# Second pass of a graph kernel: two accumulators in one PSUM bank, and two VectorE operands read from the bank left free

## The chip, the cores and the metric

One core of a Trainium2 chip runs the kernel. The metric is the device time of one execution in microseconds (us). TensorE multiplies matrices, VectorE and ScalarE do elementwise work, GpSimd issues the indirect transfers, SyncE issues the plain ones. SBUF is the working memory, PSUM (eight banks) holds what TensorE writes. Before the change the kernel takes 11120.27 us (median of 3 runs, 11118.35 to 11120.43).

## The reference, cut to what matters

The program applies four graph layers to 12500 nodes of 128 features, over 200000 edges sorted by target node. The change is in layer 1, where each edge takes the sender's row (32 scalars, 32 vectors of 3), weights from a small network of the edge's length, and the unit direction `Y1`, and the messages are summed at the receiver:

```python
m0 = w[:, 0] * ss
m1 = w[:, 1][:, :, None] * ss[:, :, None] * Y1[:, None, :]
m2 = w[:, 2][:, :, None] * vv
m3 = w[:, 3] * (jnp.einsum('emc,ec->em', vv, Y1) / SQ3)
mid_s = jnp.concatenate([m0, m3], axis=1)
mid_v = jnp.concatenate([m1, m2], axis=1)
msg_s = jax.ops.segment_sum(mid_s, receivers, num_segments=num_nodes)
msg_v = jax.ops.segment_sum(mid_v, receivers, num_segments=num_nodes)
```

## The kernel before

The edges are laid out in 196 groups of 8 tiles of 128 edges; four groups (`IG`) make one iteration of a loop, 49 iterations (`ITS`) a pass. There are five passes over the edges, numbered by their table: pass 0 (layer 0), pass 1 (layer 1, the "second pass" of the change), pass 2 (layer 2, which writes rows instead of reading them), passes 3 and 4 (layer 3). Between passes come stages over the nodes.

**Pass 1, by engine.** GpSimd issues 8 indirect gathers per group (L596), one per tile: each fetches 128 sender rows from HBM into `ring`, by a column of indices in `IDX`, which lies in SBUF. The ring has room for four groups: before group g it waits for `msg_ok[0]`, that is for the messages of group g-4, and every second group for `idx_in`, the load of indices by SyncE (L404). GpSimd does nothing else in the pass.

VectorE does, per group: `select` (L957), a comparison that makes eight 128 x 80 matrices of zeros and ones, from a row of numbers (`IOB`, in SBUF, in this pass alone; `iota_p`, in PSUM bank 7, in passes 0, 3 and 4) and the relative targets `DREL` (SBUF); then for each half group s the eight operations of `messages1` (L1149 to L1161), on 4 tiles at a time. Of these L1149 multiplies rows of the ring by the directions `y` (`ybuf`, SBUF), L1158 multiplies `scal` by `y`; L1153 and L1156 add two SBUF arrays of 128 values per partition; L1151, L1154, L1160 and L1161 take the weights `w4` from PSUM. Between the halves comes `accumulate` for the group before (L973, L975), which adds two PSUM results into `A1` and `A0`. `messages1` starts when all 8 gathers of the group have landed (`rows_in`).

TensorE does, per group: the two hidden layers of the edge network (L1538, L1543), its weights with their bias (L1555, L1546) into banks 2 and 3, and `sums1` (L1567): 32 matmuls of messages with the selection, 16 for each of two accumulators `a`, which lie in banks 4 + 2a + j%2, so 4 and 5 for a = 0, and 6 and 7 for a = 1. ScalarE does the two activations (L711, L714). SyncE loads the directions of half an iteration (two groups) into `ybuf[:, h]` after the messages that read it an iteration earlier (`y_in`), and each iteration writes a block of zeros to HBM for pass 2.

Each engine runs its own instructions in their written order; semaphores are the only tie between them. Each semaphore starts with credits (`msg_ok[0]` with 8, `aggs[1]` with 4), so a wait for a count that includes the credits can refer to work some groups back.

Of the kernel before, what the change touches and what calls it, by code (L numbers as in the profile page):

```python
# [4 lines left out]
P = 128  # L5
# [7 lines left out]
GT = 8  # L13
IG = 4
IT = GT * IG
# [3 lines left out]
W = 80  # L19
# [42 lines left out]
def gnn_kernel(nc, x, src, dst, srcl, dstl, etype, eweight, radii, evec, rbf, resident, early, out):  # L62
# [16 lines left out]
    ALU = mybir.AluOpType  # L79
# [18 lines left out]
    with ctx:  # L98
        def sb(name, shape, dt=fp32):
            return ctx.enter_context(nc.sbuf_tensor(name, shape, dt))  # L100

        def sem(name):
            return ctx.enter_context(nc.semaphore(name))
# [10 lines left out]
        IOB = sb("IOB", [P, 128], bf16)  # L114
# [9 lines left out]
        BANK = [ctx.enter_context(nc.psum_tensor(f"BANK{b}", [P, 512], fp32)) for b in range(8)]  # L124

        iota_p = BANK[7][:, 0:P]
        ew_p = BANK[7][:, P:P + IT]
        wanted = BANK[7][:, 0:P]

        def res(name, rows=P):  # L130
            a, b = RES_AT[name]
            return R[0:rows, a:b]

        def work(at, n, rows=P):
            return WORK[0:rows, at:at + n]

        def early_w(name, rows=P):
# [5 lines left out]
        sel = work(4096, 2 * GT * W).rearrange("p (s t w) -> p s t w", s=2, t=GT)  # L143
        oh = work(5376, GT * 114).bitcast(bf16).rearrange("p (t n) -> p t n", t=GT)
        msg1 = work(5376, 2048).rearrange("p (s t f) -> p s t f", s=2, t=4)
# [5 lines left out]
        ybuf = work(9472, 96).rearrange("p (h t c) -> p h t c", h=2, c=3)  # L151
# [95 lines left out]
        rad_in, clip_ok, square_ok, exp_ok, emb_ok, emb_out = (  # L247
            sem(n) for n in ("rad_in", "clip_ok", "square_ok", "exp_ok", "emb_ok", "emb_out"))
        emb_in = sem("emb_in")
        y_in = [sem(f"y_in{h}") for h in range(2)]  # L250
        h1_mm, h1_ok, h2_mm, h2_ok, w_mm = (sem(n) for n in ("h1_mm", "h1_ok", "h2_mm", "h2_ok", "w_mm"))
        s_wsel, s_t, s_scal, s_u = (sem(n) for n in ("s_wsel", "s_t", "s_scal", "s_u"))
# [13 lines left out]
        msg_ok = [sem(f"msg_ok{p}") for p in range(2)]  # L266
# [39 lines left out]
        def apart(eng):  # L306


            eng.sem_inc(carried, 1)

        def stored(k, s):

            tables = sum(UNITS // 2 + (s == (j + 1) % 2) for j in range(1, k))
            return 1 + (16 * (NB // 2 + tables) if k else 0)
# [464 lines left out]
        def _(v):  # L779
# [166 lines left out]
            def group_tiles(array, i, j):  # L946
                return array[:, ds(GT * (4 * i + j), GT)]

            def select(p, i, j, g, i_all=None):

                if p == 1:
                    v.wait_ge(aggs[p], 2 * g + 2)
                else:
                    v.wait_ge(aggs[p], g + 3)
                at = sel[:, j % 2]
                numbers = IOB if p == 1 else iota_p
                eq = v.tensor_tensor(at, numbers[:, 0:W].unsqueeze(1).to_broadcast([P, GT, W]),  # L957
                                     group_tiles(DREL, i, j).unsqueeze(2).to_broadcast([P, GT, W]), ALU.is_equal)
                if p == 0:
                    eq.then_inc(s_wsel, 1)  # L960
                    v.wait_ge(s_wsel, g + 1)
                    v.wait_ge(ew_ok, i_all + 1)
                    eq = v.tensor_tensor(at, at, ew_p[:, GT * j:GT * j + GT].unsqueeze(2).to_broadcast([P, GT, W]), ALU.mult)
                eq.then_inc(sel_ready[p], 1)

            def accumulate(p, i, j, g):

                start = v.value_load(ADDR[0:1, ds(4 * i + j, 1)], min_val=0, max_val=ADDR_MAX)
                v.wait_ge(aggs[p], 2 * g + 6 if p == 1 else g + 5)
                v.wait_ge(acc_done[p], g + 2)  # L970
                if p == 1:
                    part = A1[:, ds(start, W)]
                    v.tensor_tensor(part, part, BANK[6 + j % 2][:, 0:W], ALU.add)  # L973
                part = A0[:, ds(start, W)]
                v.tensor_tensor(part, part, BANK[4 + j % 2][:, 0:W], ALU.add).then_inc(acc_done[p], 1)  # L975

            def move_windows(p, r):

                v.wait_ge(sel_ready[p], GROUPS * (r + 1))
                v.tensor_scalar(DREL[:, :], DREL[:, :], float(W), None, ALU.subtract).then_inc(moved[p], 1)  # L980
                v.tensor_scalar(ADDR[:, :], ADDR[:, :], float(W), float(ADDR_MAX), ALU.add, ALU.min).then_inc(moved[p], 1)
# [155 lines left out]
            def messages1(i, j, s, m):  # L1137
                h, t0 = j // 2, GT * (j % 2) + 4 * s
                w4 = BANK[2 + s][:, :].rearrange("p (t k m) -> p t k m", t=4, k=4)
                rows = ring[:, j, 4 * s:4 * s + 4, :]  # L1140
                sc = rows[:, :, 0:32]
                scal, ubuf = scals[:, s], ubufs[:, s]
                vv = rows[:, :, 32:128].rearrange("p t (c m) -> p t c m", c=3)
                M = msg1[:, s]
                m1 = M[:, :, 64:160].rearrange("p t (c m) -> p t c m", c=3)
                m2 = M[:, :, 160:256].rearrange("p t (c m) -> p t c m", c=3)
                y = ybuf[:, h, t0:t0 + 4, :].unsqueeze(3).to_broadcast([P, 4, 3, 32])
                v.wait_ge(aggs[1], m + 3)
                v.tensor_tensor(m2, vv, y, ALU.mult).then_inc(s_t, 1)  # L1149
                v.wait_ge(w_mm, m + 2)  # L1150
                v.tensor_tensor(scal, w4[:, :, 1], sc, ALU.mult).then_inc(s_scal, 1)  # L1151
                v.wait_ge(s_t, m + 1)
                v.tensor_tensor(ubuf, m2[:, :, 0], m2[:, :, 1], ALU.add).then_inc(s_u, 1)  # L1153
                v.tensor_tensor(M[:, :, 0:32], w4[:, :, 0], sc, ALU.mult)  # L1154
                v.wait_ge(s_u, 2 * m + 1)
                v.tensor_tensor(ubuf, ubuf, m2[:, :, 2], ALU.add).then_inc(s_u, 1)  # L1156
                v.wait_ge(s_scal, m + 1)
                v.tensor_tensor(m1, scal.unsqueeze(2).to_broadcast([P, 4, 3, 32]), y, ALU.mult)  # L1158
                v.wait_ge(s_u, 2 * m + 2)
                v.tensor_tensor(M[:, :, 32:64], w4[:, :, 3], ubuf, ALU.mult)  # L1160
                v.tensor_tensor(m2, vv, w4[:, :, 2].unsqueeze(2).to_broadcast([P, 4, 3, 32]), ALU.mult).then_inc(msg_ok[0], 1)  # L1161

            for s in range(2):
                v.wait_ge(row_out[s], stored(2, s))
            v.memset(emb[64:128, :], 0.0).then_inc(emb_pad, 1)
            v.wait_ge(s_zero0[1], 1)
            v.wait_ge(s_zero1, 1)
            with v.Fori(0, nr) as r:
                v.wait_ge(moved[1], 2 * r + 1)
                apart(v)  # L1170
                def turn1(i, is_first):
                    n = r * ITS + i
                    for j in range(IG):
                        g = 4 * n + j
                        if j % 2 == 0:
                            v.wait_ge(y_in[j // 2], 16 * (n + 1))
                        select(1, i, j, g)
                        v.wait_ge(rows_in[1][j], 16 * GT * (n + 1))
                        messages1(i, j, 0, 2 * g)
                        if j or not is_first:  # L1180
                            accumulate(1, i, j - 1, g - 1)
                        messages1(i, j, 1, 2 * g + 1)

                turn1(0, True)
                with v.Fori(0, ITS - 1) as i:
                    turn1(i + 1, False)
                accumulate(1, ITS - 1, IG - 1, (r + 1) * GROUPS - 1)
                move_windows(1, r)
# [233 lines left out]
        def _(pe):  # L1422
            mm = nc.tensor.matmul
# [135 lines left out]
            def sums1(j, g, s):  # L1559
                m = 2 * g + s  # L1560
                if s == 0:
                    pe.wait_ge(sel_ready[1], g + 1)
                    pe.wait_ge(acc_done[1], g + 1)
                pe.wait_ge(msg_ok[0], m + 9)
                for a in range(2):
                    for t in range(4):
                        last = mm(BANK[4 + 2 * a + j % 2][:, 0:W], msg1[:, s, t, 128 * a:128 * a + 128],  # L1567
                                  sel[:, j % 2, 4 * s + t, :], start=(s == 0 and t == 0), stop=(s == 1 and t == 3))
                last.then_inc(aggs[1], 1)

            pe.wait_ge(emb_pad, 1)
# [213 lines left out]
```

## Time and profile before

| what | value |
|---|---|
| median of 3 runs | 11120.27 us |
| the profiled execution, its own time | 11130.6 us |
| its span | 11128.7 us |
| mean granted TensorE clock (share of full) | 0.707 |
| TensorE matmul busy | 7339.6 us (66%) |
| GpSimd busy | 7588.8 us (68%) |
| VectorE busy | 4777.9 us (43%) |
| ScalarE busy | 1489.7 us (13%) |

Busy shares are means over stages with different limits. On GpSimd an indirect transfer counts as busy for as long as the engine works at issuing it, about a microsecond; its data lands later. An idle time "<-issue" is one in which the engine waited for nothing that the profile shows. The profile tells the operands of an instruction by their memory: BANK is PSUM, and WORK, A, DREL, IOB, IDX and R are in SBUF.

### The profile page before, as it was taken

What the parts mean: (1) busy time and instruction counts of PE and PEld (TensorE: products, weight loads), DVE (VectorE), ACT (ScalarE), POOL (GpSimd) and SP (SyncE); (2) the same over time, 40 slices, a digit from 0 to 9 for tenths busy, and PEclk for the clock granted to TensorE, in tenths of its full rate; (3) what the DMA queues carried; (4) which work ended last, traced back from release to release, by engine and by line L of the source; (5) the groups of instructions that cost most, each with busy time, mean ns of one, the idle gap of its engine ahead of it and who ended that gap; (6) DMA issues with size and microseconds to landing.
All of it is one profiled execution on the core that took longest, in us unless ns stands there. A gap on an engine that the chain in (4) does not pass through costs nothing.

```text
span 11128.7 us, 143998 instructions
## 1 busy us (share of the span) xinstructions
PE 7339.6 (66%) x41494; PEld 6019.5 (54%) x41494; DVE 4777.9 (43%) x10878; ACT 1489.7 (13%) x2477; POOL 7588.8 (68%) x7855
## 2 busy tenths in 40 slices
PE   6888888878888888788888884244444443333334
PEld 3555555567777777677777773244444433333333
DVE  5555555565555556444444545433333341110112
ACT  3111111121111112322222221100000000000000
POOL 0777777757777775577766661577777757777775
PEclk9666666679988898999999997555555555555555
DMA  6222222233333332555555552222222222222222
GB/s 239 62 62 62 61 61 62 62 73 76 73 76 76 76 75 59 170 175 176 175 175 179 177 180 86 60 53 53 53 53 53 53 57 53 53 53 53 53 53 63
DMA packets 676580, 991.42 MB, mean 89 GB/s; under 512 B 276236, under 2 KB 483916, under 8 KB 676270
## 3 DMA queue, kind: packets, MB, share of 16 engines
q0 software_dynamic: 251008, 515.91, 17.4%
q1 hardware_dynamic: 425344, 473.35, 14.7%
q10 hardware_dynamic: 144, 1.32, 0.0%
q14 instruction: 64, 0.52, 0.0%
q8 instruction: 20, 0.33, 0.0%
HBM read 749.61 MB, written 240.34 MB: 89 GB/s over the span
## 4 chain that ended last, share of the span: by engine, by line
POOL 49%; issue 20%; PE 16%; DVE 8%; DMA 4%; DVEq 1%; POOLq 1%; ACT 1%; ACTq 0%; SPq 0%
POOL WORK L596 47%; PE BANK L1637 6%; PE BANK L1493 2%; DVE WORK L1262 2%; PE BANK L1625 2%; POOL cells L556 2%; DMA WORK<-tab,IDX 2%; DVE A L1220 1%; PE BANK L1615 1%; DMA cells<-WORK,IDX 1%; PE BANK L1607 1%; PE BANK L1447 1%; PE BANK L1448 1%; PE BANK L1462 1%; DMA tab<-WORK 0%
## 5 line engine op out<-in xcount | busy, mean ns | idle before, releaser
L596 POOL DMA_INDIRECT WORK<-tab,IDX x6272 | 5993.9, 956 | 2311.7 <-issue 2224.5
L1493 PE MATMUL BANK<-WORK 128*128 128x80 f32 x9408 | 2066.3, 410 | 2474.1 <-DMA WORK<-tab,IDX 2473.7
L1493 PEld LDWEIGHTS BANK<-WORK 128*128 128x128 f32 x9408 | 1954.1, 316 | 2709.9 <-issue 2223.0
L556 POOL DMA_INDIRECT cells<-WORK,IDX x1568 | 1537.4, 980 | 687.0 <-issue 464.1
L975 DVE TENSOR_TENSOR A<-A,BANK 128x80 f32 x784 | 185.6, 237 | 2664.0 <-PE BANK L1493 2556.0
L1567 PEld LDWEIGHTS BANK<-WORK 128*128 128x128 f32 x6272 | 837.8, 210 | 500.1 <-DVE WORK L1161 350.8
L1567 PE MATMUL BANK<-WORK 128*128 128x80 f32 x6272 | 842.2, 293 | 272.1 <-DVE WORK L1161 272.1
L1637 PE MATMUL BANK<-A,WORK 128*128 128x129 f32 x4800 | 716.4, 312 | 276.9 <-DVE WORK L1262 276.9
L1637 PEld LDWEIGHTS BANK<-A,WORK 128*128 128x128 f32 x4800 | 681.1, 226 | 293.8 <-issue 209.4
L1546 PE MATMUL BANK<-B2S,ONES 128*128 128x128 bf16 x3136 | 707.2, 226 | 0.0
L1615 PEld LDWEIGHTS BANK<-R,A 128*128 128x128 f32 x3136 | 513.7, 194 | 212.5 <-issue 197.6
L1555 PE MATMUL BANK<-R,WORK 128*128 128x128 f32 x3136 | 619.6, 322 | 0.0
L1462 PE MATMUL BANK<-WORK,ONES 128*128 128x500 bf16 (+4 forms) x2156 | 564.8, 440 | 0.0
L1615 PE MATMUL BANK<-R,A 128*128 128x128 f32 x3136 | 550.3, 298 | 0.0
L1555 PEld LDWEIGHTS BANK<-R,WORK 128*128 128x128 f32 x3136 | 524.8, 210 | 22.7 <-issue 1.1
L1625 PE MATMUL BANK<-A 80*128 80x128 f32 x3136 | 453.5, 289 | 120.0 <-DVE A L1220 119.9
L1149 DVE TENSOR_TENSOR WORK<-WORK 128x384 f32<-128x384 f32 x392 | 218.8, 558 | 694.9 <-DMA WORK<-tab,IDX 689.9
L957 DVE TENSOR_TENSOR WORK<-BANK,DREL 128x640 f32<-128x640 f32 x588 | 475.5, 816 | 27.1 <-issue 26.3
L1625 PEld LDWEIGHTS BANK<-A 80*128 80x128 f32 x3136 | 391.2, 196 | 157.6 <-DVE WORK L1293 79.4
L725 ACT ACTIVATE A<-BANK,R 128x512 f32<-128x512 f32 x392 | 269.4, 687 | 1411.4 <-PE BANK L1607 1411.4
L1462 PEld LDWEIGHTS BANK<-WORK,ONES 128*128 128x128 bf16 x2156 | 289.3, 140 | 288.2 <-issue 233.6
L1607 PE MATMUL BANK<-A,CW 128*128 128x512 f32 x784 | 419.4, 618 | 20.9 <-DMA A<-tab 20.8
(215 smaller groups left out, 8650.2 us busy)
## 6 DMA issues: line engine op xcount, KB each, us to landing
A<-cells SPq DMA_DIRECT2D x160, 975.0 KB
WORK<-tab,IDX POOLq DMA_INDIRECT x6272, 2.5
A<-in_rbf SPq DMA_DIRECT2D x196, 512.0 KB
tab<-WORK SPq DMA_DIRECT2D x100, 512.0 KB, 2.6
cells<-WORK SPq DMA_DIRECT2D x50, 780.0 KB, 6.2
A<-drow_d SPq DMA_DIRECT2D x196, 160.0 KB
tab<-WORK SPq DMA_DIRECT2D x100, 256.0 KB, 2.3
cells<-WORK,IDX POOLq DMA_INDIRECT x1568
```

The costliest lines, as they stand in the source:

```text
L556: pool.indirect_dma_start(cells, bass.IndirectOffsetOnAxis(IDX[:, j // 2, c:c + 1], 0), ring2[:, j, t, :], None).then_inc(rows_out[j], 16)
L596: pool.indirect_dma_start(ring[:, j, t, :], None, tabs[p], bass.IndirectOffsetOnAxis(IDX[:, j // 2, c:c + 1], 0))\
L957: eq = v.tensor_tensor(at, numbers[:, 0:W].unsqueeze(1).to_broadcast([P, GT, W]), group_tiles(DREL, i, j).unsqueeze(2).to_broadcast([P, GT ...
L1462: return mm(bank[:, NB * (lo - at):NB * (hi - at)], ONES[:, :], blocks[:, t, :].unsqueeze(1).to_broadcast([P, hi - lo, NB]), start=start, ...
L1493: last = mm(BANK[4 + j % 2][:, 0:W], ring[:, j, t, :], sel[:, j % 2, t, :], start=(t == 0), stop=(t == GT - 1))
L1546: return mm(to, ONES[:, :], B2S[:, k, :], start=False, stop=True)
L1555: mm(to, h2[:, 128 * t:128 * t + 128], res("w2p")[:, 128 * s:128 * s + 128], start=True, stop=False)
L1567: last = mm(BANK[4 + 2 * a + j % 2][:, 0:W], msg1[:, s, t, 128 * a:128 * a + 128], sel[:, j % 2, 4 * s + t, :], start=(s == 0 and t == 0), ...
L1607: mm(BANK[s][:, :], CW[:, :], rbf_t[:, j % 2, 512 * s:512 * s + 512], start=True, stop=True).then_inc(c_mm, 1)
L1615: mm(to, hs2[:, s, 128 * t:128 * t + 128], res("w2t"), start=True, stop=False)
L1625: last = mm(BANK[4 + s][:, 128 * t:128 * t + 128], pick[0:W, j % 2, 128 * (4 * s + t):128 * (4 * s + t + 1)], twin[0:W, j % 2, :], start=T ...
L1637: last = mm(to, match[s][:, 3 * (b - b0) + c, :], cellb[:, k, 3 * b + c, 0:FEAT + 1], start=(c == 0), stop=(c == 2))
```

## The change

Both accumulators of a group move into one bank: a = 0 in columns 0 to 79 and a = 1 in columns 128 to 207 of bank 4 + j%2. Only the first matmul of the bank has the start flag and only the last the stop flag. That leaves banks 6 and 7 unused in the pass. Bank 7 then holds `iota_p`, copied once ahead of the pass, which `select` reads in place of `IOB`, and `y_p`, a copy of the directions, which L1149 and L1158 read in place of `ybuf`. The copy is made on VectorE, one per two groups, of 48 values per partition, after a wait for the messages that read the old values and ahead of a wait for its own end (`y_kept`).

```diff
+        y_p = BANK[7][:, P:P + 3 * IT].rearrange("p (h t c) -> p h t c", h=2, c=3)
...
-                numbers = IOB if p == 1 else iota_p
-                eq = v.tensor_tensor(at, numbers[:, 0:W].unsqueeze(1).to_broadcast([P, GT, W]),
+                eq = v.tensor_tensor(at, iota_p[:, 0:W].unsqueeze(1).to_broadcast([P, GT, W]),
...
-                    v.tensor_tensor(part, part, BANK[6 + j % 2][:, 0:W], ALU.add)
+                    v.tensor_tensor(part, part, BANK[4 + j % 2][:, P:P + W], ALU.add)
...
-                y = ybuf[:, h, t0:t0 + 4, :].unsqueeze(3).to_broadcast([P, 4, 3, 32])
+                y = y_p[:, h, t0:t0 + 4, :].unsqueeze(3).to_broadcast([P, 4, 3, 32])
...
+            step(v.tensor_copy(iota_p, IOB[:, :]))
...
                             v.wait_ge(y_in[j // 2], 16 * (n + 1))
+                            v.wait_ge(msg_ok[0], 8 * n + 4 * (j // 2) + 4)
+                            v.tensor_copy(y_p[:, j // 2], ybuf[:, j // 2]).then_inc(y_kept, 1)
+                            v.wait_ge(y_kept, 2 * n + j // 2 + 1)
...
-                        last = mm(BANK[4 + 2 * a + j % 2][:, 0:W], msg1[:, s, t, 128 * a:128 * a + 128],
-                                  sel[:, j % 2, 4 * s + t, :], start=(s == 0 and t == 0), stop=(s == 1 and t == 3))
+                        last = mm(BANK[4 + j % 2][:, P * a:P * a + W], msg1[:, s, t, 128 * a:128 * a + 128],
+                                  sel[:, j % 2, 4 * s + t, :], start=(s == 0 and t == 0 and a == 0),
+                                  stop=(s == 1 and t == 3 and a == 1))
```

## Rows read from the trace of the kernel before

**Rows 1.** The page, section 1: span, and busy time by engine.

```profile
span 11128.7 us, 143998 instructions
...
PE 7339.6 (66%) x41494; PEld 6019.5 (54%) x41494; DVE 4777.9 (43%) x10878; ACT 1489.7 (13%) x2477; POOL 7588.8 (68%) x7855
```

**Rows 2.** The page, section 4: the chain that ended last, by engine and line.

```profile
POOL 49%; issue 20%; PE 16%; DVE 8%; DMA 4%; DVEq 1%; POOLq 1%; ACT 1%; ACTq 0%; SPq 0%
POOL WORK L596 47%; PE BANK L1637 6%; PE BANK L1493 2%; DVE WORK L1262 2%; PE BANK L1625 2%; POOL cells L556 2%; DMA WORK<-tab,IDX 2%; DVE A L1220 1%; PE BANK L1615 1%; DMA cells<-WORK,IDX 1%; PE BANK L1607 1%; PE BANK L1447 1%; PE BANK L1448 1%; PE BANK L1462 1%; DMA tab<-WORK 0%
```

**Rows 3.** Windows: passes 0, 1, 3 (length, busy per engine, clock, DMA, GB/s).

```profile
277.00:2246.00 1969.00, 1615.19 (x6448) 1038.89 (x6447) 1053.33 (x1806) 298.68 (x487) 1491.46 (x1568) 0.67 0.24 62
2356.00:4379.00 2023.00, 1747.66 (x11760) 1487.28 (x11760) 1184.21 (x3725) 332.31 (x441) 1532.96 (x1568) 0.90 0.31 75
...
7041.00:8993.00 1952.00, 857.15 (x4688) 808.04 (x4688) 644.18 (x977) 0.00 (x0) 1475.47 (x1564) 0.50 0.21 53
```

**Rows 4.** Waits in pass 1: total us, times, longest.

```profile
DVE WORK L1149 <- DMA WORK<-tab,IDX: 689.9, 190, 11.2
...
POOL WORK L596 <- issue: 469.6, 1541, 0.3
...
POOL WORK L596 <- DMA IDX<-in_src: 63.0, 27, 55.1
```

**Rows 5.** Source line L596, in pass 1, then in pass 3 (min/median/max ns).

```profile
L596 POOL DMA_INDIRECT WORK<-tab,IDX x1568: 940/944/1561, 2355.6 to 4365.6; - x196
...
L596 POOL DMA_INDIRECT WORK<-tab,IDX x1567: 940/944/963, 7040.9 to 8995.6; - x196
```

**Rows 6.** Groups by line in pass 1: busy us, mean ns, idle before.

```profile
L596 POOL DMA_INDIRECT WORK<-tab,IDX x1568 | 1533.4, 978 | 532.7 <-issue 469.6 <-DMA IDX<-in_src 63.0
L1567 PE MATMUL BANK<-WORK 128*128 128x80 f32 x6272 | 842.2, 293 | 272.1 <-DVE WORK L1161 272.1
...
L1149 DVE TENSOR_TENSOR WORK<-WORK 128x384 f32<-128x384 f32 x392 | 218.8, 558 | 694.9 <-DMA WORK<-tab,IDX 689.9 <-PE BANK L1567 4.8 <-issue 0.2
L1158 DVE TENSOR_TENSOR WORK<-WORK 128x384 f32<-128x384 f32 x392 | 217.0, 553 | 0.0
L1161 DVE TENSOR_TENSOR WORK<-WORK,BANK 128x384 f32<-128x384 f32 x392 | 213.9, 546 | 0.0
...
L957 DVE TENSOR_TENSOR WORK<-IOB,DREL 128x640 f32<-128x640 bf16 x196 | 161.1, 822 | 4.6 <-DMA WORK<-y_d 4.6
...
L1156 DVE TENSOR_TENSOR WORK<-WORK 128x128 f32<-128x128 f32 x392 | 111.9, 285 | 0.0
```

**Rows 7.** Timeline of pass 1: start us, duration us, engine, line.

```profile
2999.29 0.82 DVE L957 TENSOR_TENSOR WORK<-IOB,DREL 128x640 f32<-128x640 bf16 x1
...
2999.83 1.09 POOL L596 DMA_INDIRECT WORK<-tab,IDX  x1 [0.30 <-issue]
...
3004.63 0.54 DVE L1161 TENSOR_TENSOR WORK<-WORK,BANK 128x384 f32<-128x384 f32 x1
...
3004.97 0.94 POOL L596 DMA_INDIRECT WORK<-tab,IDX  x1 [0.30 <-issue]
...
3035.14 0.56 DVE L1158 TENSOR_TENSOR WORK<-WORK 128x384 f32<-128x384 f32 x1
3035.18 1.33 POOL L596 DMA_INDIRECT WORK<-tab,IDX  x1 [0.30 <-issue]
```

**Rows 8.** Groups by line in pass 0, VectorE.

```profile
L957 DVE TENSOR_TENSOR WORK<-BANK,DREL 128x640 f32<-128x640 f32 x195 | 157.8, 809 | 0.0
...
L1020 DVE COPY BANK<-A 128x32 f32 x48 | 9.3, 195 | 14.7 <-issue 14.7
```

**Rows 9.** Groups by line in pass 3.

```profile
L1493 PE MATMUL BANK<-WORK 128*128 128x80 f32 x3120 | 717.6, 425 | 945.9 <-DMA WORK<-tab,IDX 945.9
...
L1060 DVE TENSOR_TENSOR WORK<-BANK,WORK 128x800 bf16<-128x800 f32 (+1 forms) x391 | 414.5, 1102 | 25.4 <-issue 25.4
...
L957 DVE TENSOR_TENSOR WORK<-BANK,DREL 128x640 f32<-128x640 f32 x196 | 159.8, 815 | 0.0
```

More of the change, by code:

```diff
@@ L249, in gnn_kernel @@
         emb_in = sem("emb_in")
+        y_kept = sem("y_kept")
         y_in = [sem(f"y_in{h}") for h in range(2)]
```

## The prediction

> **What bounds the kernel now.** I read the page first. No engine is busy over 68% of the span [rows 1], but the chain that ended last runs through one line for 47% of it: L596, GpSimd issuing gathers, and another 20% is "issue", the short gaps between such instructions [rows 2]. So in the gather passes GpSimd sets the pace, and I went to pass 1, where the change is.
>
> The windows of the passes come next [rows 3]: TensorE is busy 1747.66 us of the 2023 of pass 1 and VectorE 1184.21, so neither fills it, though TensorE comes near. The waits settle it [rows 4]: in pass 1 GpSimd waits for nothing but the gap ahead of each gather (469.6 us over 1541 gaps, 0.30 us each) and 27 times for indices, 63.0 us, of which 55.1 us is the first one, ahead of the pass; the other 26 are 7.9 us, again 0.30 each, so plain gaps. It never waits for messages, which free room in the ring. VectorE, in contrast, waits 689.9 us for gathers to land. Pass 1 is a row of 1568 gathers back to back, and whatever VectorE or TensorE do costs nothing unless it lengthens a gather or makes them late by groups.
>
> Next, L596 by itself [rows 5]. In pass 1 the first gather starts at 2355.6 and the last at 4365.6: 2010.0 us over 1567 intervals, 1.283 us each. In pass 3 it is 1954.7 us, 1.247 us each. The difference is 2010.0 - 1954.7 = 55.3 us. The median gather is 944 ns in both, but the longest is 963 ns in pass 3 and 1561 ns in pass 1, whose mean is 978 ns [rows 6]: 1568 x (978 - 943) ns = 55 us, 943 ns being pass 3's 1475.47 us over 1564 [rows 3]. So the whole excess of pass 1 is in gathers that take longer than 944 ns, and the gaps are the same.
>
> The timeline shows which ones [rows 7]. The comparison L957 starts at 2999.29 with both inputs in SBUF (IOB, DREL); the gather that starts at 2999.83, under it, takes 1.09 us. L1158, both inputs in SBUF, starts at 3035.14, and the gather at 3035.18 takes 1.33 us. L1161, of the same size as L1158 but with one input in PSUM, starts at 3004.63, and the gather under it at 3004.97 takes 0.94 us. The lengthened ones end about 0.8 us after the VectorE instruction does: 2999.29 + 0.82 = 3000.11, gather's end 3000.92; 3035.14 + 0.56 = 3035.70, end 3036.51. A gather that starts while such an instruction reads is held until it is through.
>
> I went through the whole timeline of the pass, 1568 gathers, the first and last as in [rows 5], and counted for each VectorE line the gathers that started under it (within the part of its time in which it still streams: 0.67 us for L957, 0.41 for the 384-wide, 0.13 for the 128-wide ones) and their excess over 944 ns:
> - L1158: 88 gathers, 78 of them longer than 960 ns, 17.95 us of excess
> - L957: 97, all longer, 14.55 us
> - L1149: 78, 70 longer, 14.03 us
> - L1156: 52, 47 longer, 4.39 us; L1153: 21, 18 longer, 1.21 us
> - L1161, L1151, L1154, L1160, with one input in PSUM: 206 gathers, none longer; L973 and L975: 25, none.
>
> The sum is 52.1 of the 55 us. All five lines with excess have two SBUF inputs, and no line with one has any. L957 itself is the test of the change: in pass 0 it reads BANK and DREL and lasts 809 ns [rows 8], 125 gathers start under it, none longer; in pass 3 it lasts 815 ns, and with L1060 (1102 ns, one input in BANK) covers 201 gathers [rows 9], and none there exceeds 963 ns [rows 5].
>
> **The change part by part.**
>
> *L957 reads iota_p (PSUM) and DREL.* Removes 14.55 us. VectorE's own time goes from 822 ns [rows 6] to between 809 and 815 [rows 8, 9]: some 2 us in all, hidden, as VectorE is not on the path.
>
> *L1149 and L1158 read y_p (PSUM).* Both keep one SBUF input, the form of L1161, whose 138 covered gathers were all of normal length. Removes 14.03 + 17.95 = 31.98 us. Duration 546 ns as L1161 in place of 558 and 553 [rows 6]: hidden too.
>
> *What stays.* L1153 and L1156, 285 ns each [rows 6], still read two SBUF arrays: 5.6 us so far. How many gathers they catch depends on the phase between gathers and messages, which shifts when the other delays go. From below it is 0, when they fall between gather starts; from above I take half of their 784 executions, at the 77 ns per gather that they cost now (5.6 us over 73): 392 x 77 ns = 30 us. I take 6, the measured one, since the messages keep starting on the landing of the group's last gather.
>
> *The copy of the directions.* 98 copies of 48 values into PSUM. The nearest is L1020, 128x32 into BANK, 195 ns [rows 8]; with the wait for its own end at most twice that, 98 x 0.39 = 38 us on VectorE. Its cover is the 689.9 us that VectorE waits for gathers [rows 4]. One SBUF input and a PSUM output: nothing in the trace says that it holds a gather, and if each of 98 did for 0.2 us with the chance 0.2/1.25 of being met, it would cost 2 us. Queued behind the new waits are L957 and the messages, and for L957 TensorE's sums. The wait for msg_ok is for messages of an iteration ago, long done; the wait for y_in was there before. If the cover were gone the cost would be 38 us; it takes 4 groups of lag until GpSimd notices.
>
> *The copy of IOB once*: about 0.2 us by L1020, while the first indices are still on their way (55.1 us [rows 4]): nothing.
>
> *One bank for both accumulators.* The same 32 matmuls per group (293 ns each [rows 6]), the same two adds, the same semaphores; no instruction more. TensorE is busy 1747.66/196 = 8.92 us of 10.26 per group, and of about 10.0 after. From below I see no gain on the path; from above the nearest row is the same matmul form at 425 ns, at half the granted clock [rows 9], which I price as a rival.
>
> *Moved work* on the other queues: none; SyncE's and GpSimd's instructions are unchanged. After pass 1 all stages shift earlier by the gain.
>
> Sum: -14.55 - 14.03 - 17.95 + 0.4 (phase) + 0 = -46 us. The profiled execution took 11130.6 us (span 11128.7), 10.3 above the median of 11120.3; the saving is a difference, so the forecast on the median is 11120.3 - 46 = 11074 us.
>
> **A rule against it.** The rows say that a two-input VectorE tensor_tensor holds gathers. The Trainium skill, "SBUF — State Buffer", section "Who interferes with whom", says that such an instruction contends with GpSimd's reads of SBUF, which fits; but the same section says that a probe saw tensor_copy stall DMA and tensor_tensor not, as issuing a DMA needs the write side: by this the change would save nothing (11120). The trace disagrees, with the 310 longer gathers above.
>
> **The rivals.**
> 1. *The excess has another cause* (congestion of indices or landing, correlated with VectorE's work since both follow the gathers), and the change saves nothing: 11120. For it: pass 1 also moves more data, 75 GB/s against 53 [rows 3]. Against it: 206 gathers under equally placed one-SBUF lines without one long. 7%.
> 2. *The small adds catch more.* With the gathers evenly spaced, L1156 and L1153 lock in phase with them: residue 20 to 30 us in place of 6, so a saving of 22 to 32, 11088 to 11098; likeliest 11092. For it: messages start a fixed time after a gather. Against it: that was so before as well. 11%.
> 3. *TensorE takes over* (the slower side). If matmuls of two column ranges of one bank run slower, TensorE becomes the bound of pass 1. Place: L1567; slack is (10.26 - 8.92)/32 = 42 ns per matmul, so it is slower than before from 335 ns on. At 350 ns a group takes 8.92 + 32 x 0.057 = 10.74 us, 196 x 0.48 = +95 us: 11215; at 425 ns 8.92 + 4.22 = 13.14, +565 us. For it: TensorE is 87% busy. Against it: four matmuls in a row went to one bank before, as do eight in passes 0, 3 and 4. 3%.
> 4. *More goes than counted*: all of the 55.3 us, the adds included, and a little at the end of the pass: 11062 to 11065. 6%.
>
> **How the numbers follow.** Forecast (saving 38 to 54, 11066 to 11082): 73%. The range takes in the full excess and some on top (11062) and on the other side most of rival 2 (11094); it leaves out rivals 1 and 3 and little else, some 14%. No change can be told from within 0.2%, 22 us. Faster by over that: 73 + 11 + 6 = 90%; same 7%; slower 3%.
>
> **What would show it.** L596 in pass 1: mean 978 ns falls to 946 to 949, busy 1533 to about 1487, first to last start 2010 to about 1964 us. L957 there reads BANK, DREL at 809 to 816 ns; L1149 and L1158 show BANK and about 546 ns. No gather that starts under these three exceeds 0.96 us; the few longer ones lie under L1156 and L1153 and stay under 1.1 us. L1567 stays at 293 ns, GpSimd's waits stay gaps, passes 0, 2, 3 and 4 keep their lengths. Wrong if gathers under L1149 or L1158 stay long with an input in PSUM, if L596 waits for VectorE, or if L1567 grows past 327 ns.

## The result, and the profile after

The changed kernel takes 11080.42 us, median of 7 runs (11072.83 to 11084.91), beside 11120.05 us for the kernel before (7 runs): 39.6 us less, ratio 0.9965 with a 95% interval of 0.9953 to 0.9976, that is 27 to 52 us less. Forecast were 11074 and 46 us less, range 11062 to 11094.

The page after, span and busy time by engine, and the chain that ended last, by engine and line (L598 is L596 of before, the gather):

```profile
span 11071.5 us, 144293 instructions
...
PE 7321.6 (66%) x41494; PEld 6002.3 (54%) x41494; DVE 4800.1 (43%) x10977; ACT 1489.3 (13%) x2477; POOL 7551.6 (68%) x7855
...
POOL 46%; PE 20%; issue 19%; DVE 7%; DMA 5%; DVEq 1%; POOLq 1%; ACT 0%; ACTq 0%; SPq 0%
POOL WORK L598 44%; PE BANK L1643 6%; PE BANK L1498 5%; DMA WORK<-tab,IDX 4%; POOL cells L558 2%; PE BANK L1631 2%; DVE WORK L1267 2%; PE BANK L1621 1%; PE BANK L1613 1%; DVE A L1225 1%; PE BANK L1452 1%; PE BANK L1453 1%; DMA tab<-WORK 1%; DMA cells<-WORK,IDX 1%; PE BANK L1467 0%
```

Against [rows 1], TensorE's instructions are the same in number, VectorE has 99 more (98 copies of directions, one of the row of numbers), and GpSimd is 37 us less busy. The chain is of the same kind as in [rows 2], though 44% of it is the gather line in place of 47%, and L1498 (L1493 before), the sums of the other gather passes, has 5% in place of 2%; why it went that way more often is open, and it is far more than the 46 us at stake.

Pass 1 after: the source line of the gather in pass 1 and in pass 3 (min/median/max ns, first and last start), the waits of the stretch, and the groups by line:

```profile
L598 POOL DMA_INDIRECT WORK<-tab,IDX x1568: 940/944/1072, 2359.2 to 4323.0; - x196
...
L598 POOL DMA_INDIRECT WORK<-tab,IDX x1568: 940/944/1013, 6983.1 to 8939.3; - x196
...
DVE WORK L1150 <- DMA WORK<-tab,IDX: 568.2, 179, 10.5
POOL WORK L598 <- issue: 474.1, 1556, 0.3
...
POOL WORK L598 <- DMA IDX<-in_src: 58.5, 12, 55.1
DVE WORK L958 <- DVE BANK L1180: 25.1, 93, 0.3
...
L598 POOL DMA_INDIRECT WORK<-tab,IDX x1568 | 1487.2, 948 | 532.6 <-issue 474.1 <-DMA IDX<-in_src 58.5
...
L1572 PE MATMUL BANK<-WORK 128*128 128x80 f32 x6272 | 838.2, 292 | 226.5 <-DVE WORK L1162 226.0
...
L1150 DVE TENSOR_TENSOR WORK<-WORK,BANK 128x384 f32<-128x384 f32 x392 | 215.5, 550 | 576.9 <-DMA WORK<-tab,IDX 568.2 <-PE BANK L1572 8.1
L1159 DVE TENSOR_TENSOR WORK<-WORK,BANK 128x384 f32<-128x384 f32 x392 | 213.5, 545 | 0.0
...
L958 DVE TENSOR_TENSOR WORK<-BANK,DREL 128x640 f32<-128x640 f32 x196 | 160.5, 819 | 26.4 <-DVE BANK L1180 25.1 <-PE BANK L1572 1.1
...
L1180 DVE COPY BANK<-WORK 128x48 f32<-128x48 f32 x98 | 19.5, 199 | 4.4 <-DMA WORK<-y_d 4.4
```

What to see, against [rows 4 to 6]. The gathers of pass 1 take 1487.2 us in place of 1533.4, a mean of 948 ns in place of 978, the longest 1072 ns in place of 1561. First to last start is 4323.0 - 2359.2 = 1963.8 us in place of 2010.0: 46.2 us less. GpSimd still waits for nothing but its gaps and the first indices. The three lines now name BANK among their inputs. L1572, the sums, take 292 ns in place of 293.

The timeline, start and duration in us, early in the pass:

```profile
2371.68 0.28 DVE L1157 TENSOR_TENSOR WORK<-WORK 128x128 f32<-128x128 f32 x1
2371.73 1.05 POOL L598 DMA_INDIRECT WORK<-tab,IDX  x1 [0.30 <-issue]
...
2374.27 0.54 DVE L1159 TENSOR_TENSOR WORK<-WORK,BANK 128x384 f32<-128x384 f32 x1
2374.33 0.94 POOL L598 DMA_INDIRECT WORK<-tab,IDX  x1 [0.30 <-issue]
...
2375.39 0.81 DVE L958 TENSOR_TENSOR WORK<-BANK,DREL 128x640 f32<-128x640 f32 x1
2375.58 0.94 POOL L598 DMA_INDIRECT WORK<-tab,IDX  x1 [0.30 <-issue]
```

The gather at 2374.33 starts 0.06 us after L1159 and takes 0.94 us; in [rows 7] the one that started 0.04 us after L1158, the same line with both inputs in SBUF, took 1.33. The gather at 2375.58 lies under the comparison and is not held. The one at 2371.73 is: L1157 is the second of the two small adds that still read two SBUF arrays.

### The profile page after: what moved, and what is told of

Same layout as the page of the kernel before. It is cut to its first block, busy times and chain, and to the rows that moved or that the text cites. A ratio compares the mean times of both kernels' runs of the same rounds, so it can differ in the third digit from the quotient of the medians.

```text
span 11071.5 us, 144293 instructions
## 1 busy us (share of the span) xinstructions
PE 7321.6 (66%) x41494; PEld 6002.3 (54%) x41494; DVE 4800.1 (43%) x10977; ACT 1489.3 (13%) x2477; POOL 7551.6 (68%) x7855
## 4 chain that ended last, share of the span: by engine, by line
POOL 46%; PE 20%; issue 19%; DVE 7%; DMA 5%; DVEq 1%; POOLq 1%; ACT 0%; ACTq 0%; SPq 0%
POOL WORK L598 44%; PE BANK L1643 6%; PE BANK L1498 5%; DMA WORK<-tab,IDX 4%; POOL cells L558 2%; PE BANK L1631 2%; DVE WORK L1267 2%; PE BANK L1621 1%; PE BANK L1613 1%; DVE A L1225 1%; PE BANK L1452 1%; PE BANK L1453 1%; DMA tab<-WORK 1%; DMA cells<-WORK,IDX 1%; PE BANK L1467 0%
## 5 line engine op out<-in xcount | busy, mean ns | idle before, releaser
L598 POOL DMA_INDIRECT WORK<-tab,IDX x6272 | 5952.1, 949 | 2311.5 <-issue 2202.2
L1498 PE MATMUL BANK<-WORK 128*128 128x80 f32 x9408 | 2068.5, 411 | 2482.3 <-DMA WORK<-tab,IDX 2481.8
L1498 PEld LDWEIGHTS BANK<-WORK 128*128 128x128 f32 x9408 | 1956.4, 317 | 2716.9 <-issue 2225.0
L1572 PEld LDWEIGHTS BANK<-WORK 128*128 128x128 f32 x6272 | 838.5, 210 | 454.4 <-DVE WORK L1162 293.3
L1572 PE MATMUL BANK<-WORK 128*128 128x80 f32 x6272 | 838.2, 292 | 226.5 <-DVE WORK L1162 226.0
L958 DVE TENSOR_TENSOR WORK<-BANK,DREL 128x640 f32<-128x640 f32 x784 | 635.7, 816 | 47.6 <-DVE BANK L1180 25.1
L1150 DVE TENSOR_TENSOR WORK<-WORK,BANK 128x384 f32<-128x384 f32 x392 | 215.5, 550 | 576.9 <-DMA WORK<-tab,IDX 568.2
```

The costliest lines, as they stand in the source:

```text
L598: pool.indirect_dma_start(ring[:, j, t, :], None, tabs[p], bass.IndirectOffsetOnAxis(IDX[:, j // 2, c:c + 1], 0))\
L958: eq = v.tensor_tensor(at, iota_p[:, 0:W].unsqueeze(1).to_broadcast([P, GT, W]), group_tiles(DREL, i, j).unsqueeze(2).to_broadcast([P, GT, ...
L1498: last = mm(BANK[4 + j % 2][:, 0:W], ring[:, j, t, :], sel[:, j % 2, t, :], start=(t == 0), stop=(t == GT - 1))
L1572: last = mm(BANK[4 + j % 2][:, P * a:P * a + W], msg1[:, s, t, 128 * a:128 * a + 128], sel[:, j % 2, 4 * s + t, :], start=(s == 0 and t == ...
```

## The experiments

Two numbers serve for all runs. The first is the length of pass 1, from the first gather's start to the last's. Pass 3 has the same 1568 gathers and no VectorE instruction with two SBUF inputs; the length of pass 1 less that of pass 3 in the same execution (before: 2010.0 - 1956.1 = 53.9 us, after: 1963.8 - 1956.2 = 7.6 us) is the pass's excess, and is free of small differences between executions. The second number is the excess by VectorE line, counted over the whole timeline as in the prediction, here over the timeline's rounded 0.94 us (0.95 in `bank_iota`). In the last two columns each kernel stands beside the kernel before on the same chip.

| kernel | pass 1 us | excess over pass 3 | whole run minus before, medians | ratio (95%) |
|---|---|---|---|---|
| before | 2010.0 | 53.9 | | |
| after | 1963.8 | 7.6 | -39.6 | 0.9965 (0.9953 to 0.9976) |
| after_again | 1962.6 | 6.6 | -40.3 | 0.9966 (0.9954 to 0.9978) |
| after_third | 1964.1 | 8.1 | -45.6 | 0.9962 (0.9948 to 0.9975) |
| bank_only | 2009.3 | 53.2 | +2.8 | 1.0003 (0.9994 to 1.0012) |
| bank_iota | 2004.0 | 44.1 | -4.9 | 0.9996 (0.9987 to 1.0005) |
| bank_y | 1994.3 | 38.2 | -18.1 | 0.9987 (0.9978 to 0.9996) |
| y_select_later | 2006.2 | 50.1 | -0.2 | 1.0001 (0.9992 to 1.0010) |
| before_select_later | 2035.6 | 79.7 | +27.8 | 1.0026 (1.0017 to 1.0036) |
| twice_sbuf | 1979.2 | 23.3 | -20.7 | 0.9984 (0.9975 to 0.9993) |
| twice_psum | 1962.4 | 6.5 | -31.5 | 0.9970 (0.9959 to 0.9981) |
| copy_sbuf | 1977.0 | 21.1 | -25.8 | 0.9979 (0.9969 to 0.9988) |
| one_reduce | 1958.8 | 0.3 | -42.4 | 0.9963 (0.9949 to 0.9977) |
| one_reduce_again | 1956.3 | 0.2 | -44.6 | 0.9961 (0.9948 to 0.9975) |

**The changed kernel again.**

> The changed kernel once more, on the same chip as the three parts of it, to see how much of the run's length differs outside pass 1. Hold theory (a VectorE instruction with two SBUF inputs that is reading when a gather starts holds the gather until it is through): mean gather of pass 1 at 948 to 949 ns, first to last gather start 1963 to 1966 us, whole kernel 40 to 50 us under the kernel before. Rival (the gathers of pass 1 were short of this by chance in the profile): mean 955 ns or more.

Measured: 11087.15 us (6 runs) beside 11127.41, 40.3 us less; mean gather 948 ns, pass 1 1962.6 us. The three profiles of the changed kernel have pass 1 within 1.5 us of each other (this one 0.4 us below the least expected). The expected 40 to 50 us hold at their lower edge.

**One bank alone.** Against the changed kernel:

```diff
-                eq = v.tensor_tensor(at, iota_p[:, 0:W].unsqueeze(1)
+                numbers = IOB if p == 1 else iota_p
+                eq = v.tensor_tensor(at, numbers[:, 0:W].unsqueeze(1)
...
-                y = y_p[:, h, t0:t0 + 4, :]
+                y = ybuf[:, h, t0:t0 + 4, :]
...
-                            v.tensor_copy(y_p[:, j // 2], ybuf[:, j // 2]).then_inc(y_kept, 1)
```

> Both accumulators in one bank, but select still reads IOB and L1150 and L1159 still read ybuf, both in SBUF, with no copy of the directions. Hold theory: nothing gained, 11115 to 11125 us, mean gather of pass 1 975 to 980 ns, 300 or more gathers over 960 ns. Rival (the bank sharing itself, or the end of writes to banks 6 and 7, brought the gain): 11075 to 11085 us and a mean near 948 ns.

Measured: 11130.19 us, mean 978 ns, 390 gathers over 0.955 us (383 before). The sharing of a bank by itself shows neither gain nor cost (pass 1 2009.3 us in place of 2010.0); it only frees the bank.

**The row of numbers alone, and the directions alone.** `bank_iota` is `bank_only` with the comparison on `iota_p`; `bank_y` is the changed kernel with the comparison on `IOB`.

> One bank, and select reads iota_p in PSUM; the directions stay in SBUF and aren't copied. Hold theory: only the excess under the comparison goes, 14.6 us in the trace of before, so mean gather near 969 ns and 11100 to 11110 us. It says that the gathers under L1150 and L1159 stay long. Rival (congestion, where VectorE's operands don't matter): 11115 us or more.

> One bank, and the directions are copied to PSUM and read there; select reads IOB in SBUF. Hold theory: the excess under L1150 and L1159 goes, 32.0 us in the trace of before, the 14.6 us under the comparison stay: mean gather near 957 to 960 ns, 11083 to 11095 us. The two parts together add up to the whole change within 5 us. Rival (congestion): 11115 us or more.

Measured: neither part brings what its lines cost before. The source line of the gather in pass 1, of `bank_iota`:

```profile
L598 POOL DMA_INDIRECT WORK<-tab,IDX x1568: 943/947/1338, 2364.2 to 4368.2; - x196
```

and of `bank_y`:

```profile
L598 POOL DMA_INDIRECT WORK<-tab,IDX x1568: 940/944/1596, 2358.0 to 4352.3; - x196
```

`bank_iota` saves 53.9 - 44.1 = 9.8 us of excess where 14.6 were expected, `bank_y` 15.7 where 32.0 were. Together that is 25.5 us, and both in one kernel save 46.3. In whole runs both missed what was expected: `bank_iota`'s 11122.52 us even lie where the rival, congestion, had put them (11115 or more), and `bank_y`'s 11109.34 between the two. The gathers one by one settle it: of those that start under a line whose operand was moved, none is longer than 0.962 us, and under the lines left alone they stay long in the same pass. So operands decide that a gather is held, but the shares per line do not add. The counts by line say why:

| excess, us (gathers that start under the line) | before | bank_iota | bank_y | after |
|---|---|---|---|---|
| the comparison | 14.9 (97) | 0 (123) | 31.4 (115) | 0.2 (118) |
| first product with y | 14.3 (78) | 7.3 (65) | 0.1 (86) | 0.1 (31) |
| second product with y | 18.3 (88) | 26.5 (102) | 0.1 (84) | 0.1 (51) |
| the two small adds | 5.9 (73) | 8.1 (103) | 6.8 (87) | 7.5 (108) |

With the directions in PSUM, the comparison, unchanged, costs 31.4 us in place of 14.9; with the comparison in PSUM, the second product costs 26.5 in place of 18.3. The number of gathers caught rises by less than a fifth; how early in the VectorE instruction they start changes more, and with it how long each is held. Those under the comparison start 0.55 us into it on average before and 0.41 us in `bank_y`, and are held for 0.15 us each before and 0.27 in `bank_y`.

**The same instructions in another order.** If phase decides, moving the comparison changes the cost with no operand changed. Against `bank_y`, and likewise against the kernel before:

```diff
-                        select(1, i, j, g)
                         v.wait_ge(rows_in[1][j], 16 * GT * (n + 1))
                         messages1(i, j, 0, 2 * g)
+                        select(1, i, j, g)
```

> The kernel bank_y (one bank, directions in PSUM, select reads IOB and DREL, both in SBUF) with select moved from ahead of the group's first messages to right behind them; no instruction more or fewer. Phase theory (what a comparison of two SBUF inputs costs depends on where it stands between two gather starts): the comparison then starts about 5.4 us after the group's last gather, 0.3 to 0.4 us after a gather start, and is through before the next in most groups, so its excess falls from 31.4 us to 5 to 15, pass 1 from 1994 us to 1970 to 1980. Rival (each such instruction costs its share wherever it stands, and bank_y was slow by something else): excess and pass length stay, 1990 us or more.

> The kernel before, all operands where they were, with select moved behind the first messages of the group. Phase theory: less excess under the comparison (14.9 us before), but L1149 and L1158 of the second half come 0.75 us later and meet other gathers; pass 1 differs from 2010 us by more than 5 us, and the excess under each line differs from before. Rival (a fixed share per instruction): 2010 us within 3, the shares as before.

Measured: the cost changes a great deal, and under the comparison it rises in both kernels, where both were expected to lower it. Pass 1 takes 2006.2 us (`bank_y` 1994.3), and the comparison costs 44.3 us over 108 gathers. Expected was that it would start 5.4 us after the group's last gather; in 57 of the 196 groups it starts at 5.0 to 5.1 us, as the first messages take 2.4 us and not 2.7, and 5.0 us is four gather intervals: right at a gather start. These groups bring about half of the 44.3 us; in the others the comparison starts anywhere from 5.2 to 12 us after that gather. The timeline of that kernel shows nearly the worst case:

```profile
3018.73 0.82 DVE L959 TENSOR_TENSOR WORK<-IOB,DREL 128x640 f32<-128x640 bf16 x1
3018.81 1.56 POOL L598 DMA_INDIRECT WORK<-tab,IDX  x1 [0.30 <-issue]
```

The gather starts 0.08 us into the comparison and is held for 0.62 us. `before_select_later` takes 2035.6 us in pass 1 and 11152.89 us in all, 27.8 us slower than before with the same instructions: its comparison costs 33.0 us (14.9 before), its first product 16.3, its second 17.1 and its small adds 13.5. The gathers caught under the comparison are about as many as without the move, but start earlier in it: 0.29 us into it in place of 0.41 in `y_select_later`, 0.39 in place of 0.55 here. That phase decides is shown; which way a move goes I could not tell ahead.

**One more instruction, by its operands.** Three kernels on the changed one, each with one more VectorE instruction of 128x640 per group ahead of `select`, which writes `sel` once more:

```diff
+                if p == 1:
+                    v.tensor_tensor(at, IOB[:, 0:W].unsqueeze(1).to_broadcast([P, GT, W]),
+                                    group_tiles(DREL, i, j).unsqueeze(2).to_broadcast([P, GT, W]), ALU.is_equal).then_inc(extra, 1)
+                    v.wait_ge(extra, g + 1)
```

The twin reads `iota_p` in place of `IOB`, the third is `v.tensor_copy(at, at)`.

> The changed kernel with one more comparison per group ahead of select, of the same 128x640 size, with both inputs in SBUF (IOB, DREL); it writes sel, which select then writes again. Hold theory: 196 more instructions that can hold a gather, each for up to 0.67 us: 97 of them did so in the kernel before for 14.6 us, so 10 to 40 us more than the changed kernel (random phase would give 196 x 0.67 x 0.67 / 2 / 1.25 = 35 us). Rival (VectorE's load as such, or congestion): the same as its twin with an operand in PSUM.

> The twin of the run above: the additional comparison reads iota_p in PSUM and DREL in SBUF. Hold theory: nothing lost against the changed kernel, 11072 to 11085 us, mean gather 946 to 951 ns, although VectorE is 160 us busier. Rival (load or congestion): the same loss as the twin, 10 to 40 us.

> The changed kernel with an fp32 copy SBUF to SBUF of 128x640 (sel onto itself) per group ahead of select. It has one input. If only second inputs hold a gather: nothing lost, mean 946 to 951 ns. If a copy that runs at twice the rate also takes GpSimd's way into SBUF, as the Trainium skill, SBUF - State Buffer, section Who interferes with whom, says: gathers under it are long, up to 0.35 us each, 196 x 0.35 x 0.35 / 2 / 1.25 = 10 us at random phase, 4 to 20 us in all.

Measured: the two comparisons differ in one operand alone, in its memory and with it in its type (`IOB` holds bf16, `iota_p` fp32). That it is not the type is seen from the products: all their operands are fp32, and they too stop holding gathers once one operand is in PSUM (`bank_y`). With two SBUF inputs the excess rises from 7.6 to 23.3 us, and 84 gathers that start under it are long, all 84; with one in PSUM it is 6.5 us, and of 122 gathers under it one is long. VectorE's load as such costs the pass nothing. In whole runs the twins lie 10.8 us apart (11100.96 and 11090.18 us), with intervals that overlap. Those of the twin with an operand in PSUM lie outside the 11072 to 11085 expected, although its pass 1 (1962.4 us) is as short as the changed kernel's; its profile has the longest pass 2 of all (2202.0 us from first to last scatter; 2187.7 to 2201.2 in the others, with no order by edit).

The copy has one input and holds gathers too: excess 21.1 us. The timeline of `copy_sbuf` shows a second way:

```profile
2385.32 1.06 POOL L599 DMA_INDIRECT WORK<-tab,IDX  x1 [0.30 <-issue]
...
2385.77 0.49 DVE L960 COPY WORK<-WORK 128x640 f32<-128x640 f32 x1
```

This gather was already 0.45 us on its way when the copy began, and takes 1.06 us. Of 56 gathers that had run for 0.44 to 0.53 us when a copy started, 55 took 0.12 to 0.19 us longer; of 21 in `twice_sbuf` at the same point when the comparison of two SBUF inputs started, none did. A copy that starts up to 0.33 us ahead of a gather holds it like the comparison does, 37 gathers by up to 0.30 us. The Trainium skill, "SBUF — State Buffer", section "Who interferes with whom", names both kinds as contending with GpSimd, the two-input tensor_tensor on reads alone and such a copy on its write side as well. The two places in the gather agree with it; that the first is a read of indices and the second a write is an inference.

**The rest of the excess.** In the changed kernel:

```diff
-                v.tensor_tensor(ubuf, m2[:, :, 0], m2[:, :, 1], ALU.add).then_inc(s_u, 1)
+                v.tensor_reduce(ubuf, m2.rearrange("p t c m -> p t m c"), AX.X, ALU.add).then_inc(s_u, 1)
...
-                v.wait_ge(s_u, 2 * m + 1)
-                v.tensor_tensor(ubuf, ubuf, m2[:, :, 2], ALU.add).then_inc(s_u, 1)
...
-                v.wait_ge(s_u, 2 * m + 2)
+                v.wait_ge(s_u, m + 1)
```

> The changed kernel, with the two adds of 128 values that still read two SBUF arrays (L1154, L1157) replaced by one reduction over the three components, which has one input. Hold theory: the last 7 us of excess go, every gather of pass 1 is about 944 ns, mean 943 ns, first to last start 1955 to 1957 us, the kernel 5 to 8 us under the changed one, so 11068 to 11075 us. Rival (the residue is from other things than two SBUF inputs): mean stays 948 ns. Rival (the reduction, at a stride, takes so long that messages come late): GpSimd still does not notice, as it has room for four groups.

> The changed kernel with one reduction in place of the two adds, again. Hold theory: pass 1 at 1955 to 1959 us, no gather over 0.965 us, and the whole run 5 to 8 us under after_third; with medians that differ by 5 us from call to call the trace shows it more surely than the whole run. Rival: no difference in the pass.

> The changed kernel, on the same chip as one_reduce_again, to tell the two apart in whole runs. Hold theory: pass 1 from first to last gather start 1962 to 1965 us, with 7 us of excess under L1154 and L1157.

Measured, the gather's source line in pass 1 and the reduction in `one_reduce_again`:

```profile
L598 POOL DMA_INDIRECT WORK<-tab,IDX x1568: 940/944/961, 2357.7 to 4314.0; - x196
...
L1154 DVE TENSOR_REDUCE WORK<-WORK 128x128 f32<-128x384 f32 x392 | 228.8, 584 | 0.0
```

No gather is over 961 ns, and pass 1 is 1956.3 us, as long as pass 3 (1956.1): nothing of the excess is left. The pass is 7.8 us shorter than in `after_third`. The whole runs do not show it: 11080.54 us against 11079.46, in which intervals 30 us wide hide 8 us. In the profiles the two differ by 6.6 us the other way in pass 2 (2198.7 against 2192.1), which no edit touched. So it is better by the trace in the pass and not told apart in the whole. `one_reduce` missed three of its bounds: mean 945 ns and pass 1958.8 us, as its gathers had a median of 945 ns in pass 1 and its pass 3 was longer too (1958.5), and the whole run, 11079.20 us where 11068 to 11075 were expected.

## Why the prediction was right, and where it was not

- *What bounds the pass.* GpSimd's row of gathers, before and after; VectorE got 99 instructions more and the pass became shorter. Right.
- *The excess and its cause.* Gathers that start while a VectorE instruction reads two SBUF inputs are held. Shown by the pair `twice_sbuf` and `twice_psum`, by `bank_only`, and by where the held gathers end: all 312 of pass 1 before that took over 0.97 us end 0.81 to 0.83 us after a VectorE instruction with two SBUF inputs does, and all 99 after. Rival 1 is out, and so is the rule against the change, by which it would have saved nothing. The count by rounded times missed some 30 gathers at the end of L1158, held by about 0.02 us each, 0.7 us in all. The total of 55.3 us was 1.4 too high: pass 3's 1954.7 us was for 1567 gathers, and with the first one it is 1956.1.
- *The sum.* -46 forecast; 46.2 measured in pass 1, and 47.4 and 45.9 in its two repeats, so the agreement to some tenths is luck. The last two edits' terms, though, "Removes 14.55 us" and "Removes 14.03 + 17.95 = 31.98 us", are not what each part removes: alone they bring 9.8 and 15.7. That step failed as it stood. The sum held only because the change takes all three large lines at once, so that none is left to catch what the others let go.
- *What stays.* 5.6 us foreseen, 0.4 allowed for phase; 7.5 us measured (108 gathers, not 73), so this term was too small by 1.5 us. Rival 2's lock of the small adds, 20 to 30 us, did not come.
- *The copy of the directions.* Mis-sized: 195 ns was right (199), but its wait costs 25.1/93 = 0.27 us more, so 19.5 + 25.1 = 45 us on VectorE in place of at most 38. Its cover held: the wait for gathers went from 689.9 to 568.2 us and GpSimd noticed nothing. No gather was held by it; the 2 us set against that are 3.1 as the working stands (98 x 0.2 x 0.16), or 1.6 with the mean hold at half of 0.2 us.
- *L957's and L1149's duration.* 819 ns and 550 ns, 3 and 4 ns over what was forecast; hidden. One gather under the comparison took 0.961 us, just over the 0.96 foreseen as the most.
- *One bank.* 292 ns per matmul, 293 before; rival 3 is out.
- *The whole.* 39.6, 40.3 and 45.6 us in three sets of runs against 46. All three intervals hold 46, and the passes outside the change, which the prediction said would keep their lengths, did not quite: between the two profiled executions, 57.2 us apart, pass 2 became 10.4 us shorter and pass 0 4.0 us longer (1968.8 to 1972.8). The change need not be the cause of either: pass 2 differs by up to 14.3 us among the profiles, and pass 0 takes 1971.2 to 1976.4 us in all but that of before, `before_select_later` included, whose pass 0 has the code of before. Whether a few us of the gain are given back elsewhere stays open.

## What to carry to other kernels

Where GpSimd issues indirect transfers back to back and sets the pace, compare each one's duration with that in a stretch where VectorE is quiet: the difference is a price that VectorE's operands may cause, and putting one of two SBUF inputs in PSUM takes it away although VectorE itself gets no faster. So did a reduction in place of two adds; having one input is no guarantee, as the fp32 copy shows. Do not price such edits line by line: what one line lets go another catches, so take all of them away, and test a mere reordering, which here was worth 28 us to the worse.

## What the runs showed of the hardware that was not expected

- The cost of a held gather depends on the phase so much that the same instructions in another order changed pass 1 by 25.6 us (2010.0 to 2035.6).
- Which of the two is held is a matter of hundredths of a microsecond. Of the gathers before, those that started up to 0.038 us after L1149 took their usual 0.94 us, and L1149 up to 627 ns in place of 557; from 0.047 us on the gather was held, for 0.38 us, and L1149 took its usual time. Under L1149 these are the gathers of the prediction's count that were not long. The timeline of `bank_y` has both cases:

```profile
2553.16 0.89 DVE L959 TENSOR_TENSOR WORK<-IOB,DREL 128x640 f32<-128x640 bf16 x1 [0.26 <-DVE BANK L1181]
2553.19 0.94 POOL L598 DMA_INDIRECT WORK<-tab,IDX  x1 [0.30 <-issue]
...
2471.25 0.83 DVE L959 TENSOR_TENSOR WORK<-IOB,DREL 128x640 f32<-128x640 bf16 x1 [0.26 <-DVE BANK L1181]
2471.30 1.60 POOL L598 DMA_INDIRECT WORK<-tab,IDX  x1 [0.30 <-issue]
```

- Pass 0 pays the same price. L943, a scalar_tensor_tensor with both arrays in SBUF, runs 49 times there; 32 of the 37 gathers that start under it before are long, 11.4 us in all, and 13.3 to 16.3 us in the other profiles. That moving one of its arrays would bring this back is not tested. From the timeline of before:

```profile
1830.89 0.68 DVE L943 SCALAR_TENSOR_TENSOR WORK<-WORK 64x512 f32<-64x512 f32 x1
1830.92 1.47 POOL L596 DMA_INDIRECT WORK<-tab,IDX  x1 [0.30 <-issue]
```

- An fp32 copy of 128x640 from SBUF to SBUF holds a gather at two places, its start and about half a microsecond in; a tensor_tensor with two SBUF inputs only at the start.
- The reduction of 384 values per partition at a stride took 584 ns and held none of the 170 gathers that started in its first 0.44 us (`one_reduce_again`), while the copy, which has one input as well, does hold them.
